# Earlier loads of the first context and tile-wise stores of x in a two-layer transformer kernel

### Which function is being tuned?

```python
# step 2: 8 experts, the best 2 of each row
logits = ln(x) @ W_gate + b_gate
_, top_idx = jax.lax.top_k(logits, 2)
y_all = jax.nn.relu(jnp.einsum('bsd,edh->bseh', ln(x), W_e) + b_e)
x = x + jnp.tanh(g_ffn[0]) * jnp.take_along_axis(y_all, top_idx[..., None], axis=2).mean(axis=2)

# step 3: cross attention, 32 query heads on 8 groups of 32 columns; keys and values are both the context
scores = jnp.einsum('bsgrd,btgd->bgrst', q(ln(x)), ctx) / math.sqrt(32) + mask
probs = jax.nn.softmax(scores, axis=-1)
x = x + jnp.tanh(g_xattn[1]) * jnp.einsum('bgrst,btgd->bsgrd', probs, ctx).reshape(b, s, 1024)

# step 4: MLP 1024 -> 3584 -> 1024, operands rounded to fp8 with a scale per row and 128 columns
D = gelu(fp8(ln(x)) @ fp8(W0).T + bias0)
x = x + jnp.tanh(g_ffn[1]) * (fp8(D) @ fp8(W1).T + bias1)
```

### Which lines change?

The eight context tiles of the first batch get buffers of their own (in the place of the query operand of the even row tiles, which is written later) and one semaphore. They are loaded once the last expert tile has turned its rows and used its first weight block, ahead of the last three result stores. ScalarE waits for all eight before the first key. The mask load moves ahead of the second batch's context. x goes to the output tensor in eight stores, each as soon as both halves of a tile have been added; SyncE waits for them within the cross attention's block, and the MLP no longer stores x or waits for it. The loads of the second batch keep the two buffers.

```diff
@@ cross_attention
+    rc = k.Region(q_at + NH1 * P * 4)
+    ctx0 = [rc.take(f"a_first_ctx{j}", [P, G1, HD1], F32) for j in range(KT1)]
+    ctx_of = lambda n: ctx0[n] if n < KT1 else ctx[n % 2]
...
     def sync(sp):
-        for n in range(B * KT1):
-            if n >= 2:
+        sp.wait_ge(k.s_expert_added, 4)
+        sp.dma_start(mask[:], a["mask"]).then_inc(s_in, 16)
+        for n in range(KT1, B * KT1):
+            if n >= KT1 + 2:
                 sp.wait_ge(s_kl, n - 1)
             sp.dma_start(ctx[n % 2][:], a["ctx"][n]).then_inc(s_ctx[n % 2], 16)
-            if n == KT1 - 1:
-                sp.wait_ge(k.s_expert_added, 4)
-                sp.dma_start(mask[:], a["mask"]).then_inc(s_in, 16)
+
+        for n in range(NT):
+            sp.wait_ge(s_add, 2 * n + 2)
+            sp.dma_start(k.outv[:, n, :], X[:, n]).then_inc(s_spill, 16)
+        sp.wait_ge(s_spill, 16 * NT)
+
+    def first_context(sp):
+        for n in range(KT1):
+            sp.dma_start(ctx0[n][:], a["ctx"][n]).then_inc(s_ctx0, 16)
...
         def keys(b):
             for t in range(KT1):
                 n = b * KT1 + t
-                act.wait_ge(s_ctx[t % 2], 16 * (n // 2 + 1))
+                if n < KT1:
+                    act.wait_ge(s_ctx0, 16 * KT1)
+                else:
+                    act.wait_ge(s_ctx[t % 2], 16 * (t // 2 + 1))
...
@@ experts_and_cross_attention, SyncE
+            sp.wait_ge(s_ht, 2 * NS)
+            sp.wait_ge(s_used, NU * (NS - 1) + 1)
+            nxt.first_context(sp)
             for j in range(NS - 3, NS):
                 store(j)
-            sp.wait_ge(s_used, NS * NU)
             nxt.sync(sp)
@@ fp8_mlp
-            sp.dma_start(k.outv, X[:]).then_inc(s_spill, 16)
             sp.dma_start(b1[:], a["b1"]).then_inc(s_b, 16)
...
-            sp.wait_ge(s_spill, 16)
             sp.wait_ge(s_b, 16)
...
                 if f == 0:
-                    if t == 0:
-                        dve.wait_ge(s_spill, 16)
                     dve.tensor_copy(acc[:, t], o).then_inc(s_ea, 1)
```

More of the change, by code:

```diff
@@ L1064, in cross_attention @@
     s_in = sem("a_mask_loaded")
+    s_ctx0 = sem("a_first_context_loaded")
     s_ctx = [sem(f"a_context_loaded{j}") for j in range(2)]
@@ L1072, in cross_attention @@
                          "a_added").split()]
-    s_nst = sem("a_next_stats")
+    s_nst, s_spill = sem("a_next_stats"), sem("x_spilled")
     s_mv, s_ve, s_rs = sem("a_meanvar"), sem("a_var_plus_eps"), sem("a_rstd")
@@ L1133, in keys @@
                     act.wait_ge(s_kt, 2 * (n - 1))
-                act.activation(V[:, t, :, 0, :], ctx[t % 2][:], ACT.Copy)
-                act.activation(ks[t % 2][:, :, 0:2, :], bc(ctx[t % 2][:], 2, 2), ACT.Copy).then_inc(s_kh, 1)
+                act.activation(V[:, t, :, 0, :], ctx_of(n)[:], ACT.Copy)
+                act.activation(ks[t % 2][:, :, 0:2, :], bc(ctx_of(n)[:], 2, 2), ACT.Copy).then_inc(s_kh, 1)
                 if t >= 1:
@@ L1326, in keys @@
                 dve.wait_ge(s_kh, n + 1)
-                dve.tensor_tensor(V[:, t, :, 1, :], ctx[t % 2][:], V[:, t, :, 0, :].bitcast(F32), ALU.subtract)
-                dve.tensor_tensor(ks[t % 2][:, :, 2:4, :], bc(ctx[t % 2][:], 2, 2), ks[t % 2][:, :, 0:2, :].bitcast(F32),
+                dve.tensor_tensor(V[:, t, :, 1, :], ctx_of(n)[:], V[:, t, :, 0, :].bitcast(F32), ALU.subtract)
+                dve.tensor_tensor(ks[t % 2][:, :, 2:4, :], bc(ctx_of(n)[:], 2, 2), ks[t % 2][:, :, 0:2, :].bitcast(F32),
                                   ALU.subtract).then_inc(s_kl, 1)
@@ L1420, in cross_attention @@
     nxt = Core()
-    nxt.s_mv, nxt.QG = s_mv, QG
+    nxt.s_mv, nxt.QG, nxt.first_context = s_mv, QG, first_context
     nxt.sync, nxt.first_rstd, nxt.gpsimd, nxt.scalar, nxt.tensor, nxt.vector = sync, first_rstd, gpsimd, scalar, tensor, vector
@@ L1871, in fp8_mlp @@
     eb = [rt.take(f"f_e{t}", [P, D], BF16) for t in range(NT)]
-    s_spill, s_b = sem("x_spilled"), sem("bias1_loaded")
+    s_b = sem("bias1_loaded")
     s_b0 = sem("bias0_loaded")
```

### Where does the old version spend its time?

The page is one execution under the profiler, slowest core; times in us unless marked ns, Lnnn a source line. Parts: engine busy times, 40 slices in busy tenths (PEclk is TensorE's granted clock), DMA queues, the critical chain, the costliest instruction groups (busy, mean ns, idle before and its releaser), DMA issues. The chain is left out here.

```text
span 2708.4 us, 37723 instructions
## 1 busy us (share of the span) xinstructions
PE 2334.9 (86%) x12950; PEld 1849.1 (68%) x12950; DVE 2058.5 (76%) x3555; ACT 1825.7 (67%) x4187; POOL 238.5 (9%) x231
## 2 busy tenths in 40 slices
PE   6998889865399992899998999994289999999998
PEld 4665666632277772688887888883267778778777
DVE  4556666654488876899997999995987889888875
ACT  3566565642277762698887888895876767767754
POOL 1111111121200003010000101001300000000000
PEclk7689787767699995899998999997589999999999
DMA  8000000000665624000000000002000000000003
GB/s 314 1 1 1 1 1 1 1 0 2 250 224 181 216 100 182 1 1 1 1 1 13 1 1 1 1 2 78 8 24 20 20 20 24 20 20 24 20 8 125
DMA packets 33809, 129.67 MB, mean 48 GB/s; under 512 B 5354, under 2 KB 7427, under 8 KB 28948
## 3 DMA queue, kind: packets, MB, share of 16 engines
q1 hardware_dynamic: 29012, 110.48, 11.6%
q0 software_dynamic: 4608, 16.78, 1.6%
HBM read 161.33 MB, written 40.89 MB: 75 GB/s over the span
## 5 line engine op out<-in xcount | busy, mean ns | idle before, releaser
L1354 DVE CUSTOM_DVE_ANT_0 a_probs<-psum,mask 128x1024 f32<-128x1024 f32 x256 | 310.5, 1214 | 54.0 <-PE psum L1250 53.9
L1363 DVE TENSOR_TENSOR a_PT_lo<-psum,a_PT_hi 128x512 fp32r<-128x512 f32 x512 | 328.6, 683 | 14.4 <-ACT a_PT_hi L1165 14.3
L1165 ACT ACTIVATE a_PT_hi<-psum 128x512 fp32r<-128x512 f32 x512 | 277.4, 593 | 84.1 <-PE psum L1262 83.9
L1155 ACT ACTIVATE a_probs<-a_probs,a_smin 128x1024 f32<-128x1024 f32 x256 | 294.6, 1151 | 27.5 <-DVE a_smin L1354 27.5
L1262 PE MATMUL psum<-ident,a_probs 128*128 128x128 f32 x2048 | 277.8, 278 | 17.2 <-DVE a_PT_lo L1363 16.8
L1262 PEld LDWEIGHTS psum<-ident,a_probs 128*128 128x128 f32 x2048 | 234.0, 142 | 67.0 <-issue 34.9
L1279 PE MATMUL psum<-a_PT_hi,a_V 128*64 128x256 f32 x1024 | 278.3, 300 | 1.4 <-DVE a_PT_lo L1363 1.4
L1806 DVE TENSOR_TENSOR We_lo<-We_raw,We_hi 128x2048 fp32r<-128x2048 f32 x92 | 209.8, 2292 | 60.0 <-ACT We_hi L1640 59.9
L1279 PE MATMUL psum<-a_PT_lo,a_V 128*32 128x256 f32 x1024 | 236.3, 280 | 0.0
L1640 ACT ACTIVATE We_hi<-We_raw 128x2048 fp32r<-128x2048 f32 x92 | 176.1, 1918 | 78.1 <-PE psum L1709 54.8
L1963 ACT ACTIVATE f_v<-f_raw,f_inv 128x128 f32<-128x128 bf16 x512 | 156.1, 390 | 54.8 <-PE psum L2075 37.9
(11 more groups left out here) (296 smaller groups left out, 5268.8 us busy)
## 6 DMA issues: line engine op xcount, KB each, us to landing
We_raw<-in_we SPq DMA_DIRECT2D x92, 1024.0 KB
f_raw<-in_w SPq DMA_DIRECT2D x56, 256.0 KB, 2.6
e_hs<-e_slots SPq DMA_DIRECT2D x23, 512.0 KB, 3.4
e_results<-e_y SPq DMA_DIRECT2D x23, 512.0 KB, 2.6
X<-in_x SPq DMA_DIRECT2D x8, 512.0 KB, 8.3
out_x<-X SPq DMA_DIRECT2D x1, 4096.0 KB, 12.7
f_x<-out_x SPq DMA_DIRECT2D x8, 512.0 KB, 7.0
out_x<-f_x SPq DMA_DIRECT2D x8, 512.0 KB, 2.7
```

The lines of the kernel that those rows point to most:

```text
L1155: act.activation(Pb[:, w % NPB, :], Pb[:, w % NPB, :], ACT.Exp, scale=-1.0, bias=smin[:, n % 2, h:h + 1], accum_out=rsum[:, n % 2, h:h + 1 ...
L1165: act.activation(PTh[j][:, 4 * half:4 * half + 4, h % 2, :], bank[4 + half].rearrange("p (c q) -> p c q", q=P), ACT.Copy).then_inc(done, 1)
L1354: dve.tensor_tensor_reduce(Pb[:, w % NPB, :], sc, mask[:, n % TB], -1.0, 3e38, ALU.add, ALU.min, smin[:, n % 2, h:h + 1]).then_inc(s_m, 1)
L1363: dve.tensor_tensor(PTl[j][:, c, h % 2, :], bank[4 + half].rearrange("p (c q) -> p c q", q=P), PTh[j][:, c, h % 2, :].bitcast(F32), ALU.su ...
```

### What were the times without the change?

| | |
|---|---|
| time, median of 3 runs | 2705.68 us (2704.47 to 2709.49) |
| time of the profiled execution | 2710.15 us |
| span of the profiled execution | 2708.4 us |
| TensorE busy | 2334.9 us (86%) |
| VectorE busy | 2058.5 us (76%) |
| ScalarE busy | 1825.7 us (67%) |
| GpSimd busy | 238.5 us (9%) |
| mean granted clock of TensorE | 0.888 |

### What was expected?

Two handovers between stages, each waiting for a DMA while TensorE has nothing to do, were taken as the bound where the change acts; 13 + 8.5 = 21.5 us off, 2705.7 to 2684 us, range 2678 to 2691.

### Did it help?

Run time went down by 0.76%.

The changed kernel takes 2683.15 us (2675.64 to 2685.47), the kernel before 2705.93 us (2704.47 to 2709.49) beside it: 22.8 us less from median to median. The ratio taken over the runs is 0.9924, 95% interval 0.9904 to 0.9944, which is 20.6 us less (15.2 to 26.0). The profiled execution took 2684.42 us with a span of 2682.7 us, 25.7 us less than the span before.

The account below looks back on a forecast made before the run.

Parts of the forecast that it names:

- The keys wait for their context: Start of the cross attention: ScalarE waits 14.4 us for eight context loads before the first batch's keys; 13 us would go.
- The next limit: Start of the cross attention: first pair of gathered expert results there by about 1035, ahead of additions beginning near 1038.5.
- Whatever the attention starts earlier, it ends earlier: Cross attention behind the keys: queries, mask and scores would follow 13 us earlier.
- The weight load stands behind the 4 MB store: Start of the MLP: first weight load queued behind the store of x; 3.7 us instead of 13.4 once that moves.
- The barrier would come 1 us later: End of the attention: waiting for the last 512 KB store of x costs 0 to 2.7 us, taken as 1.
- The second handover: From attention to MLP: weight load 9.7 us sooner, less 1 us for the barrier, about 8.5 us gained.
- The way to a slower kernel: Last three result stores held back 35 us by the early loads: kernel at 2715 us; chance of slower 0.02.
- the two handovers: Borders before and after the cross attention, both waiting for a DMA with TensorE idle; 13 and 8.5 us would go.

### Why was the prediction right?

The main cause of the measured outcome: the two stretches at the borders of the cross attention in which the engines waited for a DMA became shorter by 13.3 us (30.38 to 17.11) and by 9.4 us (17.60 to 8.24) in the trace. TensorE had little or nothing to do in them: it was busy for 9.77 us of the first before and after, and not at all in the second. The kernel went from 2705.93 to 2683.15 us, 22.8 us less by the medians and 20.6 (15.2 to 26.0) by the ratio of the runs; 21.5 less, 2684 us, had been predicted. That the median came within 1 us of it is partly luck, as that interval is wide. Each part was also measured by itself: the early context loads alone took 0.995 of the time before (13.5 us less), the tile-wise stores alone 0.9975 (6.8 us less, 1.1 to 12.2); the product of the two ratios, 0.9925, is next to the 0.9924 of both together, closer than their intervals warrant. The traces show the sum better than the times do: each part alone shortens its own stretch as in the changed kernel and leaves the other one as it was.

- **The keys wait for their context; 13 of the 14.4 us of wait would go.** Right. The last early load had landed by 1014.8, and ScalarE began its first instruction for the attention, a table load, at 1017.33. From that table load to the first addition of an expert result the stretch fell from 30.38 to 17.11 us, 13.27 less, and to 17.12 with the early loads alone. The prediction put it all down to the context being there in time. With each tile in its own buffer but the loads behind the result stores, the stretch was 25.26 us: 8.15 us come from the early place and 5.12 from buffers of their own with one wait for all. Through the two shared buffers SyncE had waited 18.4 us, in six waits, until VectorE let one go. So the mechanism held, but with two causes where one had been named.
- **The next limit, the gathered expert results, lies behind the keys.** Right. The first addition follows the last key copy of VectorE at once, at 1034.44, and VectorE has no wait for a gather there. The first two gathers were issued at 1020.70 and 1022.11 and landed in 4.6 to 5.4 us, so the pair was there by about 1027.5, 7 us ahead; the estimate had been 3.5 us (1035 for the pair against 1038.5 for the keys).
- **Whatever the attention starts earlier, it ends earlier.** Right. From the first addition to the last one it took 805.93 us before, 805.40 in the changed kernel, 805.45 with the early loads alone and 805.68 with the stores alone.
- **The weight load stands behind the 4 MB store.** Right. From the start of the MLP to the first maximum that VectorE takes over a weight piece it was 13.38 us before and 3.92 after, where 3.7 had been predicted. Its two parts were off in opposite directions: the load was issued 0.37 us into the stage instead of 1, and took 3.5 us to land instead of 2.7, so that the sum came this close is luck. With the whole store kept in the MLP but issued behind the first four weight loads it was 3.96 us and the kernel took 9.5 us less: it is the store's place ahead of the load that cost the time, and not the 4 MB as such. The Trainium skill ("DMA: Bandwidth & Descriptors", Two DMAs through the same engine are not ordered) says that descriptors of one queue on one DMA engine start in order; these two runs agree with it.
- **The barrier would come 1 us later, since it has to wait for the last 512 KB.** This term was mis-sized. It came 4.32 us behind the last addition instead of 4.22, so 0.1 us. The last store was issued at 1839.87 and landed 2.6 us later, by about 1842.5, 1.1 us after VectorE's last statistics; the other engines start again only at 1844.17. So a part of the barrier seems to run beside it, but which one is not shown. The second handover therefore gave 9.4 us and not 8.5 (which was 9.7 - 1 = 8.7, rounded down).
- **The way to a slower kernel: the loads hold back the result stores by 35 us.** It did not happen. GpSimd's first gather, which waits for the last of these stores, came 3.37 us behind the table load, and 3.72 us before. The first of the three stores did go out later, 4.29 us ahead of the table load instead of 18.96, but only the last one, which needs the last tile, is on the way to the gathers.

The spans of the two profiled executions differ by 25.7 us, 3 more than the two handovers. Of that, 3.75 us arose ahead of the change: the same pair of VectorE operations of the experts starts at 815.19 before and at 811.44 after, where both programs still do the same work. ScalarE's table load at the end of the experts lay at 1016.86 to 1021.08 over the profiled executions of six kernels, and the one of the kernel before was the latest. What moves it was not tried. Another 1.2 us went the other way, in the MLP. There the start of the product differs:

```profile
1976.50:1980.00 3.50, 3.50 (x14) 2.87 (x13) 1.42 (x2) 2.96 (x10) 0.00 (x0) 0.73 0.01 2
```

```profile
1949.60:1953.10 3.50, 3.50 (x11) 2.83 (x10) 1.42 (x3) 2.97 (x10) 0.00 (x0) 0.50 0.01 2
```

These are the first 3.5 us of the product's matmuls in the MLP, of the kernel before and then of the changed one, in the view by stretches: busy time of TensorE, its weight loads, VectorE, ScalarE and GpSimd, then the granted clock. It was 0.73 in one and 0.50, the lower level of 1.2 GHz, in the other; matmuls followed each other every 0.43 us at that level and every 0.23 us after, and from the first of them to the end the MLP took 731.8 and 733.0 us. The moment of the rise goes with the execution and not with the change: with the tile-wise stores alone, whose MLP is the program of the changed kernel, the same stretch took 731.5 us, and in the changed kernel with its context loads behind the result stores 733.0. The Trainium skill ("TensorE: Matmul & The Clock Gate", What you observe) says that the moment of the rise differs from run to run, by 500 ns either way in its example of 64 matmuls in a row; here, behind short bursts of transposes, six more matmuls ran at the slow pace, so the two rises lay about 2.5 us apart, a wider spread. Six times the 0.20 us that a slow matmul costs are the 1.2 us.

### What carries over to other kernels?

At a border between stages, look at what the first instruction of the new stage waits for and at what stands ahead of it in the same DMA queue: a large transfer that nobody needs soon belongs behind the small one that everybody needs, and moving it costs one line. A load that depends on nothing in the stage before can be issued beside that stage's last tile, if its buffer lies where nothing is alive any more; the wait that it takes away is read from the idle time of the engine that uses it, and what limits next has to be checked by its own time. Differences of a few us between two traces should be cut at fixed points of the program first, since the part ahead of the change moves too.

### What did the runs show of the hardware?

A load of 128 KB lands later beside gathers, and later still behind a large load of its own queue. These lines give the times from issue to landing of context loads in the kernel before: first of the eight for the first batch, issued from 1021.45 to 1042.82 around and beside the gathers; then of the two that were issued right behind the 2 MB mask load at 1058.12; then of the last six of the second batch, with no gathers about:

```profile
DMA to landing us min/median/max: 2.8/4.6/6.3
```

```profile
DMA to landing us min/median/max: 9.7/10.3/10.9
```

```profile
DMA to landing us min/median/max: 1.9/2.1/2.1
```

In the changed kernel the eight early loads, beside the last expert tile, landed like this:

```profile
DMA to landing us min/median/max: 2.0/2.3/3.5
```

So the same 128 KB took up to 6.3 us beside the gathers and up to 3.5 us ahead of them. The two loads behind the mask took 9.4 and 10.6 us in the changed kernel too, which looks like the wait behind the 4 MB store again, on a smaller scale. I had also not expected the last store of x to be nearly free: 512 KB that the barrier has to wait for moved it by 0.1 us.
